# Attention stage of a fused layer kernel: scores and maxima in rings of three single banks, one max and one exponential per head, values of two steps together

**Profile.** How to read it: one execution, slowest core, us unless ns; L and a number is a source line. 1 busy time by engine, 2 the same in 40 slices (tenths; PEclk the granted TensorE clock), 3 DMA queues, 4 the chain that set the end, 5 groups by cost and what they waited for, 6 DMA issues and landing times. The chain is left out here.

```text
span 6536.8 us, 143730 instructions
## 1 busy us (share of the span) xinstructions
PE 5705.4 (87%) x58240; PEld 2966.8 (45%) x58240; DVE 4488.8 (69%) x5869; ACT 4080.1 (62%) x5682; POOL 4184.5 (64%) x4596
## 2 busy tenths in 40 slices
PE   5888888876999999999999999999999999999677
PEld 3444444442444444444444444444444444444454
DVE  6888888875666666666666666666666666665899
ACT  4554554543766666666666666666666666666455
POOL 3444443445777777777777777777777777776111
PEclk8888888986999999999999999999999999999888
DMA  1122222226776777777777676677677777775332
GB/s 54 62 77 79 66 73 79 70 73 182 208 211 208 209 211 208 209 210 211 208 211 211 207 212 211 205 212 212 203 212 208 208 212 209 208 212 158 116 108 93
DMA packets 835594, 1100.96 MB, mean 168 GB/s; under 512 B 69936, under 2 KB 780660, under 8 KB 834932
## 3 DMA queue, kind: packets, MB, share of 16 engines
q1 hardware_dynamic: 834932, 1091.77, 56.0%
HBM read 568.20 MB, written 523.23 MB: 167 GB/s over the span
## 5 line engine op out<-in xcount | busy, mean ns | idle before, releaser
L1057 DVE TENSOR_REDUCE at_mx_sb<-at_mx 128x2 f32<-128x1024 f32 x2048 | 2508.4, 1225 | 1539.3 <-PE at_mx L1128 1539.3
L986 ACT ACTIVATE at_p<-at_st 128x1024 f32<-128x1024 f32 x2048 | 2097.4, 1024 | 1118.8 <-PE at_st L1099 1118.8
L962 POOL TENSOR_TENSOR at_pos<-at_win,at_one 128x384 f16<-128x384 f32 x2048 | 1694.6, 827 | 859.1 <-DMA at_win<-scr_tab 856.3
L964 POOL TENSOR_TENSOR at_pos<-at_win,at_pos 128x384 f16<-128x384 f32 x2048 | 1874.0, 915 | 160.8
L1162 PE MATMUL at_o<-at_p,at_v 128*32 128x256 f32 x16384 | 1229.7, 389 | 0.1
L981 ACT ACTIVATE at_tab<-at_tab_bank 128x384 f32<-128x384 f32 x2048 | 1004.1, 490 | 344.2 <-PE at_tab_bank L1140 313.9
L1115 PE MATMUL at_mx<-at_k,at_q 55*128 55x128 f16 (+3 forms) x6912 | 882.2, 296 | 170.5 <-DVE at_mx_sb L1057 138.4
L1099 PE MATMUL at_st<-at_ident_h,at_pos 128*128 128x128 f16 x11264 | 965.2, 219 | 0.0
L1088 PE MATMUL at_st<-at_q,at_k 55*128 55x512 f16 (+3 forms) x6912 | 841.7, 295 | 0.0
L1140 PE MATMUL at_tab_bank<-at_wt,at_q 51*128 51x384 f16 x2048 | 675.0, 330 | 140.7 <-ACT at_tab L981 110.8
L1099 PEld LDWEIGHTS at_st<-at_ident_h,at_pos 128*128 128x128 f16 x11264 | 748.1, 98 | 21.7 <-issue 3.7
(11 more groups left out here) (184 smaller groups left out, 6322.9 us busy)
## 6 DMA issues: line engine op xcount, KB each, us to landing
scr_tab<-at_tab SPq DMA_DIRECT2D x1024, 384.0 KB, 3.6
at_win<-scr_tab SPq DMA_DIRECT2D x1024, 384.0 KB, 4.2
at_k<-scr_k SPq DMA_DIRECT2D x768, 64.0 KB, 3.0
scr_v<-pj_vp SPq DMA_DIRECT2D x32, 1024.0 KB, 5.3
at_v<-scr_v SPq DMA_DIRECT2D x128, 256.0 KB, 3.1
pj_xl<-in_x SPq DMA_DIRECT2D x32, 512.0 KB, 6.2
scr_x<-pj_xb SPq DMA_DIRECT2D x32, 512.0 KB, 3.0
at_q<-scr_q SPq DMA_DIRECT2D x256, 64.0 KB
```

Source lines behind the costliest of these rows:

```text
L962: pool.tensor_tensor(part[:, 0:TW], src[:], one[:].to_broadcast([P, TW]), ALU.mult).then_inc(tab_hi, 1)
L964: pool.tensor_tensor(part[:, LO:WW], src[:], part[:, 0:TW], ALU.subtract).then_inc(tab_lo, 1)
L986: act.activation(pt[s % PTS][:], st[s % 2][:], ACT.Exp).then_inc(exp_done, 1)
L1057: dve.tensor_reduce(mx[i // NT][:, kh, i % NT::NT], mx_bank[:].rearrange("p (hh c) -> p hh c", hh=HP), AX_X, ALU.max, negate=True).then_in ...
```

**Starting point.**

| what | before |
| --- | --- |
| median of three runs | 6538.88 us (6530.51 to 6547.08) |
| the profiled execution, its own time | 6538.63 us |
| its span | 6536.8 us |
| TensorE busy | 5705.4 us, 87% |
| VectorE busy | 4488.8 us, 69% |
| ScalarE busy | 4080.1 us, 62% |
| GpSimd busy | 4184.5 us, 64% |
| between 3000 and 3400 us: TensorE, VectorE, ScalarE, GpSimd busy | 372.58, 251.64, 277.37, 315.09 us |
| granted TensorE clock in that stretch, share of full speed | 1.00 |

**Computes.**

```python
qkv = (x @ Wqkv.T + bqkv).reshape(b, s, h, 3 * hd)
q, k, v = jnp.split(qkv, 3, axis=-1)
...
content = jnp.einsum('bhik,bhjk->bhij', q, k) / scale
offsets = jnp.clip(idx[None, :] - idx[:, None], -w, w) + w
rp = jnp.einsum('bhik,rk->bhir', q, Wr) + br
pos = jnp.take_along_axis(rp, jnp.broadcast_to(offsets, (b, h, s, s)), axis=-1)
attn = jax.nn.softmax(content + pos, axis=-1)
out = jnp.einsum('bhij,bhjk->bhik', attn, v)
```

**Patch.** The scores and the maxima each get a ring of three banks of 512 columns, one bank for one head of one step (`unit`), in place of double banks for both heads. The maximum and the exponential are taken per head, each with its own semaphore count. Every second step now takes the values of two steps, and the other steps none; the ring of exponentials shrinks from eight tiles to four. The outputs are turned in the table's bank and copied to SBUF by ScalarE ahead of the division. In steps 6 and 14 the near scores go ahead of `turn_maxima`. The table's matmul and its copy move later within steps 3, 6 and 14, and the matmul within the steps that follow them. In even steps with an early table, `maxima_main` begins with the second head.

```diff
-PTS = 8
+PTS = 4
...
+RING = 3
+
+
+def unit(n, s, hh):
+
+    return (n * STEPS + s) * HP + hh
...
-        st = [m.ps(f"at_st{i}", [P, S]) for i in range(2)]
-        mx_bank = m.ps("at_mx", [P, HP * CH])
+        st = [m.ps(f"at_st{i}", [P, CH]) for i in range(RING)]
+        mx_bank = [m.ps(f"at_mx{i}", [P, CH]) for i in range(RING)]
         tab_bank = m.ps("at_tab_bank", [P, CH])
         o_bank = m.ps("at_o", [P, CH])
...
-        def values_at(s):
-
-
-            if s < 2:
-                return [(-1, STEPS - 2 + s)]
-            if s < 5:
-                return []
-            return [(0, x) for x in range(2 * (s - 5), 2 * (s - 5) + 2)] if s < 8 else [(0, s - 2)]
+        OUT = 3
+        EARLY, MID, LATE = range(3)
+
+        def table_place(s):
+
+
+            if s == OUT or s in TURNS:
+                return LATE
+            return MID if s - 1 == OUT or s - 1 in TURNS else EARLY
...
             def exp(n, s):
-                act.wait_ge(st_ready, n * STEPS + s + 1)
                 wait_pos(act, av_done, n * STEPS + s + 1 - PTS)
-                act.activation(pt[s % PTS][:], st[s % 2][:], ACT.Exp).then_inc(exp_done, 1)
+                for hh in range(HP):
+                    act.wait_ge(st_ready, unit(n, s, hh) + 1)
+                    act.activation(pt[s % PTS][:, hh * CH:(hh + 1) * CH], st[unit(n, s, hh) % RING][:], ACT.Exp)\
+                       .then_inc(exp_done, 1)
+
+            def take_outputs(n):
+                act.wait_ge(out_ready, n + 1)
+                wait_pos(act, att_done, n)
+                act.activation(outs[:].rearrange("p x h v -> p (x h v)"), tab_bank[:, 0:NTI * HP * (HD + 1)], ACT.Identity)\
+                   .then_inc(out_taken, 1)
 
             def body(n, on):
                 for s in range(STEPS):
-                    if s == 2 and on(-1):
-                        copy_o(n - 1)
-                    if s not in TURNS and on(2):
+                    if table_place(s) != LATE and on(2):
                         take_table(n + 2, s)
                     if on(0):
                         exp(n, s)
-                    if s in TURNS and on(2):
+                    if s == 1 and on(-1):
+                        copy_o(n - 1)
+                    if s == OUT and on(-1):
+                        take_outputs(n - 1)
+                    if table_place(s) == LATE and on(2):
                         take_table(n + 2, s)
...
             def normalise(n):
 
-                dve.wait_ge(out_ready, n + 1)
-                out = o_bank[:, 0:NTI * HP * (HD + 1)].rearrange("p (x h v) -> p x h v", x=NTI, h=HP)
-                dve.reciprocal(rden[:].unsqueeze(3), out[:, :, :, HD:HD + 1]).then_inc(rden_done, 1)
+                dve.wait_ge(out_taken, n + 1)
+                dve.reciprocal(rden[:].unsqueeze(3), outs[:, :, :, HD:HD + 1]).then_inc(rden_done, 1)
                 dve.wait_ge(rden_done, n + 1)
...
-                dve.tensor_tensor(att[:].rearrange("p x (h v) -> p x h v", h=HP), out[:, :, :, 0:HD],
+                dve.tensor_tensor(att[:].rearrange("p x (h v) -> p x h v", h=HP), outs[:, :, :, 0:HD],
...
-                    if s == 4 and on(-1):
-                        normalise(n - 1)
...
-                        dve.wait_ge(mx_ready, p * STEPS + w + 1)
-                        dve.tensor_reduce(mx[i // NT][:, kh, i % NT::NT], mx_bank[:].rearrange("p (hh c) -> p hh c", hh=HP),
-                                          AX_X, ALU.max, negate=True).then_inc(mx_done, 1)
+                        for hh in range(HP):
+                            dve.wait_ge(mx_ready, unit(p, w, hh) + 1)
+                            dve.tensor_reduce(mx[i // NT][:, kh, hh * NT + i % NT:hh * NT + i % NT + 1],
+                                              mx_bank[unit(p, w, hh) % RING][:], AX_X, ALU.max, negate=True)\
+                               .then_inc(mx_done, 1)
+                    if s == OUT + 1 and on(-1):
+                        normalise(n - 1)
...
-                wait_pos(pe, exp_done, n * STEPS + s - 1)
...
                 for at, (v, ta, tb) in enumerate(runs):
                     for hh in range(HP):
-                        r0 = hh * HB
-                        pe.matmul(st[s % 2][:, hh * CH + ta * P:hh * CH + tb * P].rearrange("p (t c) -> p t c", c=P),
+                        r0, b = hh * HB, unit(n, s, hh)
+                        if at == 0:
+                            wait_pos(pe, exp_done, b - RING + 1)
+                        pe.matmul(st[b % RING][:, ta * P:tb * P].rearrange("p (t c) -> p t c", c=P),
...
                 jt, half = s // 2, s % 2
                 for hh in range(HP):
                     for i in alternate(jt, half):
-                        w0, col = (jt - i + 1) * P, hh * CH + (i // 2) * P
+                        w0, col = (jt - i + 1) * P, (i // 2) * P
                         for x in (0, LO):
-                            mm = pe.matmul(st[s % 2][:, col:col + P], pos[n % NSL][:, i, hh, x + w0:x + w0 + P], ident_h[:],
-                                           start=False, stop=(x == LO), skip_group_check=True)
-                mm.then_inc(st_ready, 1)
-
-            def maxima_main(n, w):
+                            mm = pe.matmul(st[unit(n, s, hh) % RING][:, col:col + P], pos[n % NSL][:, i, hh, x + w0:x + w0 + P],
+                                           ident_h[:], start=False, stop=(x == LO), skip_group_check=True)
+                    mm.then_inc(st_ready, 1)
+
+            def maxima_main(n, w, order):
...
-                wait_pos(pe, mx_done, n * STEPS + w)
...
                 for at, (v, ta, tb) in enumerate(runs):
-                    for hh in range(HP):
-                        r0 = hh * HB
-                        pe.matmul(mx_bank[:, hh * CH + ta * P:hh * CH + tb * P].rearrange("p (t c) -> p t c", c=P),
+                    for hh in order:
+                        r0, b = hh * HB, unit(n, w, hh)
+                        if at == 0:
+                            wait_pos(pe, mx_done, b - RING + 1)
+                        pe.matmul(mx_bank[b % RING][:, ta * P:tb * P].rearrange("p (t c) -> p t c", c=P),
                                   q[r0:r0 + ROWS, i * P:(i + 1) * P], tiles(k, r0, v)[:, kh, ta:tb, :],
...
                 for hh in range(HP):
-                    c0 = hh * CH + (js[0] // 2) * P
-                    mm = pe.matmul(mx_bank[:, c0:c0 + len(js) * P].rearrange("p (t c) -> p t c", c=P), ident_h[:],
+                    c0 = (js[0] // 2) * P
+                    mm = pe.matmul(mx_bank[unit(n, w, hh) % RING][:, c0:c0 + len(js) * P].rearrange("p (t c) -> p t c", c=P), ident_h[:],
...
-                mm.then_inc(mx_ready, 1)
+                    mm.then_inc(mx_ready, 1)
...
@@ -1154,8 +1177,8 @@
                 jt, half = x // 2, x % 2
                 if x == 0:
                     pe.wait_ge(v_loaded[n % NSL], (n // NSL + 1) * 16)
-                    wait_pos(pe, att_done, n)
-                pe.wait_ge(exp_done, n * STEPS + x + 1)
+                    wait_pos(pe, o_copied, n)
+                pe.wait_ge(exp_done, unit(n, x, HP - 1) + 1)
...
-            def outputs(n):
+            def outputs(n, tables):
 
                 pe.wait_ge(o_copied, n + 1)
+                pe.wait_ge(tab_taken, tables)
                 pick = ident[:].rearrange("p (hh q2 w) -> p q2 hh w", hh=HP, q2=2)[:, :, :, 0:HD + 1]
-                out = o_bank[:, 0:NTI * HP * (HD + 1)].rearrange("p (q2 tt half hh v) -> p half tt q2 hh v", q2=2, tt=2, half=2, hh=HP)
+                out = tab_bank[:, 0:NTI * HP * (HD + 1)].rearrange("p (q2 tt half hh v) -> p half tt q2 hh v", q2=2, tt=2, half=2, hh=HP)
...
                 for s in range(STEPS):
                     p, w = max_of(n, s)
                     turn = s in TURNS and on(1)
+                    place = table_place(s)
+                    before = min(n + 2, npairs) * STEPS + (s if on(2) else 0)
                     if on(0):
                         scores_main(n, s)
-                    if s not in TURNS and on(2):
+                    if place == EARLY and on(2):
                         table(n + 2, s)
                     if turn:
-                        turn_maxima(n + 1, TURNS.index(s), min(n + 2, npairs) * STEPS + (s if on(2) else 0))
+                        if on(0):
+                            scores_near(n, s)
+                        turn_maxima(n + 1, TURNS.index(s), before)
                     if on(p - n):
-                        maxima_main(p, w)
+                        maxima_main(p, w, (1, 0) if place == EARLY and s % HP == 0 else (0, 1))
+                    if place == MID and on(2):
+                        table(n + 2, s)
+                    if on(p - n):
                         maxima_near(p, w)
-                    if on(0):
+                    if on(0) and not turn:
                         scores_near(n, s)
-                    if s == 3 and on(-1):
-                        outputs(n - 1)
-                    for d, x in values_at(s):
```

(26 more changed lines are left out.)

**Estimate beforehand.** TensorE's fixed order was taken to bound the kernel. From 6539 us, 680 us of waits and changeovers went, 384 us for the exponential and 90 us for the table came: about 6335 us, range 6170 to 6560 us (8 in 10).

**Effect.** The kernel now needs 1.2% more time.

The kernel took 6617.14 us, median of four runs (6612.32 to 6617.33), against 6538.24 us before: a ratio of 1.0118, with a 95% interval from 1.0105 to 1.0131. The forecast was 6335 us.

What follows compares the result with a forecast made beforehand.

Steps and rivals of the forecast that it cites:

- What bounds the kernel: Where the change acts, TensorE's fixed order was to bound the kernel, a pair taking some 35 us.
- The waits to be removed: TensorE's waits on maxima, table copy and negated maxima, 273 us, plus 300 us hidden ahead of weight loads; most would go.
- strongest doubt: Ahead of TensorE's weight loads, the hidden 300 us might be an artefact of modelled ends; with split heads, about 6785 us.
- The gain of joined values: Taking values in pairs saves one of two changeovers, 0.1 us in eight steps of a pair: 100 us.
- The new wait for the exponential: Second head's scores wait for the first head's previous exponential, about 0.5 us in six odd steps of a pair: 384 us.
- The step that failed: After even steps, eight near matmuls take about 0.6 us of issue, so the first head is ready some 0.2 us early.
- The other two terms: On ScalarE, the exponential starts about 0.1 us after its data and takes 0.59 us.
- other doubt: The new exponential wait might also split the paired heads of the scores, another 0.2 us in six steps: 150 us.
- The table behind the updated queries: After a turn the table comes sooner behind the row update and waits about 0.35 us twice a pair: 90 us.
- a term put at nothing: Later tables, with the maxima ring and earlier near scores, would remove most shown and hidden waits; no added table-copy wait counted.

**Why the prediction was wrong.**

The prediction added up a kernel before of 6539 us, less 680 us for waits and changeovers removed, plus 384 us for a new wait on the exponential and 90 us for a table behind the updated queries: about 6335 us. Measured were 6617.14 us. Times of single steps below are means over some 100 pairs from the middle of the stage, from the recorded starts of matmuls.

**The main cause.** TensorE takes its work in the order of its program, and the block of values between two steps had been the cover under which the other engines emptied the PSUM banks. The change took that cover away after every even step, and in the same move let the next step's scores depend on the exponential of the step just before. With three single banks the second head of a step writes the bank that the first head of the step before has just left. In the six odd steps of a pair that follow no turn (1, 3, 5, 9, 11 and 13) the second head's scores start 0.60 or 0.71 us behind the first head's, where they start 0.003 us apart if nothing waits, and the rest of the step moves with them: steps 1, 5, 9, 11 and 13 take 1.30 to 1.42 us to their near maxima in place of 0.704 us. Over the six steps that is 4.0 us a pair, or 513 us over 128 pairs. It ate most of the 4.5 us of waits a pair (579 us) that the change removed, and two smaller waits turned the rest into a loss. Two runs show it from two sides: with the values put back into every step and all else kept, the kernel took 6306.15 us; with the values in pairs but the odd steps' scores moved behind the maxima, 6368.53 us. Both are well under the 6538.24 us before, so neither the split instructions nor the later tables made it slower than before. No run put the two together.

**What bounds the kernel** was named rightly: TensorE's order of work. ScalarE and VectorE got more to do (277.37 to 289.90 us and 251.64 to 259.05 us busy of 400), and neither is full; what counts of them is how long TensorE stands for one of their instructions.

**The waits to be removed**, 273 us shown and 300 us hidden ahead of weight loads, were sized well: before the change they came to 4.5 us a pair, 579 us. The prediction's strongest doubt was that the hidden part might exist only in the profile's modelled ends of matmuls. By the recorded starts it was real.

**The gain of joined values**, put at 100 us, came to 90 us: a pair's values fell from 8.73 to 8.02 us. That is in part luck. The prediction counted 0.1 us in eight steps, but the kernel before already took two blocks together in steps 5, 6 and 7, so only five joins were new, and each saved 0.14 us: two blocks take 1.003 us, two single ones 2 x 0.572 us. The Trainium skill, page "TensorEngine Tiling (Array Packing)", section "Key Properties", says that a change of tiling mode drains TensorE; the 0.14 us agrees with one entry and one exit of the values' mode less, though no run here shows the drain itself. What the gain left out is that the block moved was worth more as cover: with the values joined and nothing else changed, the kernel before took 6710.34 us, 2.7% more.

**The new wait for the exponential**, named and put at about 0.5 us in six steps, 384 us: the mechanism was right and the size was off. It cost 0.60 to 0.71 us, 513 us. The step that failed is that the first head would be ready "some 0.2 us before the end", counted from eight near matmuls in every even step. Only the even steps ahead of steps 3 and 11 have eight; there the first head was complete 0.16 us before TensorE came to the next scores. The even steps ahead of steps 1, 5, 9 and 13 have four, and the first head was complete 0.04 us before. A near matmul is issued every 0.056 us but its record is 0.22 us long, so the first head's last one ends when most or all of the second head's are issued. The other two terms held: the exponential started 0.10 us after its data and took 0.597 us. A further 0.055 us, from its end to the second head's scores, was left out. So TensorE held the second head back for -0.16 + 0.10 + 0.60 + 0.055 = 0.60 us, or 0.71 us behind four near matmuls. The prediction's other doubt, that parting the two heads would cost 0.2 us a step on top, did not come true: the steps lost what the second head was held back, 0.597 against 0.597 us in step 11 and 0.711 against 0.706 us in step 9.

**The table behind the updated queries**, 90 us: the two turning steps lose 0.43 and 0.51 us, 120 us a stage, so the size was near. The near maxima, the last work ahead of the table, take 0.529 us to the table's start, where they took 0.122 us to the work that followed them before. The rest, by estimate 0.1 us in step 14, is a wait for the negated maxima.

**What was missing**, a term put at nothing, is the table in the three steps after one whose table goes last (4, 7 and 15). The prediction said that the later tables "remove most" of the wait for ScalarE's copy. In the kernel before, the tables of steps 6 and 14 already went last; of the three steps that the section on the change names, only step 3 is new there, and the tables of steps 4, 7 and 15 moved behind the maxima. From a table that goes last to the next one 0.915 us pass, before in step 6 as after in all three: 0.333 us of matmul, 0.491 us of copy, and 0.09 us between them. ScalarE stood idle for 0.40 to 0.84 us ahead of the copy, so no exponential was in its way. The work now ahead of the next table does not fill 0.915 us, so it still waits, 33 times in 400 us, and by estimate 0.31 us of each such step is lost (the weight loads show 9.2 us in 33 waits). That is 0.95 us a pair, 122 us. Against the kernel before, steps 7 and 15 still come out 0.22 and 0.30 us shorter, but step 4, which had not waited, 0.47 us longer.

The sum of the phases, in us a pair, closes, where each wait is taken against an estimate of its step without waits: 4.52 of waits and 0.70 of values less, 4.01 + 0.94 + 0.95 more, which is 0.68 more; a pair went from 35.10 to 35.78. A comparison that needs no estimate of a step without waits gives the same: against before, the six odd steps take 1.86 us more, steps 0, 2, 8, 10 and 12 take 0.65 us less, steps 4, 7 and 15 together 0.05 us less, the turning steps 0.20 us more and the values 0.71 us less, 0.66 us more in all. Times 128 the 0.68 us are 87 us; the measured time rose by 79 us, and the rest lies outside the pairs averaged here. Of the 282 us between forecast and result 129 us are the exponential's wait, 122 us by estimate the tables, 30 us the turning steps.

**What to carry to other kernels.**

In an engine that keeps its program's order a block of work that depends on nothing recent is a cover: before two of them are joined to save a changeover (0.14 us here), ask what the engine will wait for where the second one stood (0.60 to 0.71 us here). With a ring of banks count the work between the last write of a bank's forerunner and its next use, for every position in the pattern and not on average: with a ring of three and two heads in a step one head always waits for the step just before. Count also how much is issued behind the last write, step by step: four near matmuls or eight made 0.71 us or 0.60 us here. Of two changes made at once one can hide what the other is worth: the rings with single blocks of values gave 0.9648 of the time before, joined blocks alone 1.0272, both together 1.0118.

**What the runs showed of the hardware that was not expected.**

Matmuls on different halves of the array's rows did not start in program order. In the odd steps the program has the table (rows from 64) ahead of both heads of the maxima, but the first head's maxima (rows from 0) start at 3022.39 us and the table at 3022.49 us, behind the second head's scores in its own half. Steps 9, 11 and 13 show it alike in the means over more than 100 pairs. The Trainium skill, page "TensorE: Matmul & The Clock Gate", section "Part 3: Packing small matmuls — row/col tiling", states that matmuls start and end in strict order; by the recorded starts of this trace that does not hold across row halves.

No bank is left to lengthen the ring: the change uses three for scores, three for maxima, one for the table and one for the outputs. The Trainium skill, page "PSUM — Partial Sum Buffer", section "Specifications (TRN2)", gives eight banks a partition, so a fourth bank of scores would have to come from one of the other three. That was not tried, and no run here shows what it would give.
